# An attention and feed-forward block on 8 cores: the last quad's second half of queries first, ScalarE normalising batch 2, cos/sin spread in float32r pairs, row maxima in two-row transfers, new orders

### What is the reference?

```python
xn = _layernorm(x, axis=-1)                        # x: (16, 1024, 256) float32
# attention: 16 heads of 16
q, k = _rope(q, k)                                 # cos and sin of position x frequency
scores = jnp.einsum('bhtd,bhsd->bhts', q, k) / jnp.sqrt(jnp.float32(Dh))
scores = jnp.where(causal, scores, -jnp.inf)
probs = jax.nn.softmax(scores, axis=-1)
out = jnp.einsum('bhts,bhsd->bhtd', probs, v)
# feed-forward: base product plus 8 gated low-rank experts
result = jnp.einsum('bsd,od->bso', x, base_w) + base_b
lora_out = jnp.einsum('bsr,erd,bse->bsd', mid, lora_B, gating.astype(jnp.float32))
x = x + _L0_attn_ref(xn, ...) + _L0_ffn_ref(xn, ...)
```

### What does the change do?

- The last quad (7) takes the second half of its queries first: its maxima MAX.7.6 to 19, then its exponentials E.7.5 to 17, then MAX.7.0 to 5 and E.7.0 to 4. Its row maxima become two pieces (RM, MT and MR 8 and 9) where they were one. The output product that ends the kernel now takes the first half of the rows.
- The normalised rows of the second batch are made by ScalarE (scale and bias) and no longer by GpSimd; GpSimd computes the bias, minus mean times inverse deviation.
- The cos/sin rows are split into a float32r part (ScalarE, AH) and the rest (VectorE, AL), and each of the four spreading products is two float32r products instead of one float32 product. Their tiles lie elsewhere.
- The two rows of maxima of a quad's 64 partitions go in one transfer per partition half, where each row had its own: 2 transfers for a whole quad (4 before), 4 for a half (8 before). The transposed tile has 128 partitions (64 before) for a whole quad.
- The step orders of all engines and the table of banks are new. Code paths for a rotation shared by ScalarE and GpSimd are added, but no order uses them.

```diff
@@ -60,11 +60,27 @@
...
-PIECES = [(0, (0,)), (0, (1,))] + [(q, (0, 1)) for q in range(1, NQ)]
+PIECES = [(0, (0,)), (0, (1,))] + [(q, (0, 1)) for q in range(1, LASTQ)] + [(LASTQ, (1,)), (LASTQ, (0,))]
+LAST_HALVES = (1, 0)
+
+
+def region_order(q):
+
+    return list(range(E_FIRST[1], NREG)) + list(range(E_FIRST[1])) if q == LASTQ else list(range(NREG))
+
+
+def first_max(q):
+
+    return NMAX0 if q == LASTQ else 0
...
+def rows_of_piece(p):
+
+    return 16 * 2 * (PAIRS if len(PIECES[p][1]) == 1 else 1)
...
-    CS.0.3 CS.0.2 CS.0.0-1 T.0.0-1 V.0.0-1 QK.0.1 T.0.3 QK.0.0 T.0.2 V.0.3 V.0.2 QK.0.5 QK.0.3 QK.0.6 VB.0.0 QK.0.2 QK.0.4 GT.0.0 QK.0.7 F.0.0 F.0.2-3
...
-    MT.0.8 E.6.15 PV.6.5 E.6.16 PV.6.6 E.6.17 PV.6.7-8 E.7.0 PV.6.9 E.7.1-5 PV.7.0 E.7.6-7 PV.7.1 E.7.8-9 PV.7.2 E.7.10 PV.7.3 E.7.11-12 PV.7.4 E.7.13
-    PV.7.5 E.7.14 PV.7.6 E.7.15 SS.1.0 E.7.16-17 PV.7.7 SV.1.0 PV.7.8-9 O.1.2 SS.1.1 O.1.1 SV.1.1 O.1.0 LP.1.0
+    CS.0.1 CS.0.3 CS.0.2 T.0.1 CS.0.0 T.0.0 V.0.1 QK.0.0-1 T.0.2-3 V.0.0 QK.0.2-3 V.0.3 V.0.2 QK.0.7 QK.0.6 VB.0.0 QK.0.5 GT.0.0 QK.0.4 F.0.0 F.0.2-3
...
+    MT.0.8 E.6.11 PV.6.4 E.6.12 MAX.7.1 E.6.13 PV.6.5 E.6.14 MAX.7.2 E.6.15 PV.6.6 E.6.16 MAX.7.3 E.6.17 PV.6.7 E.7.5-6 PV.6.8-9 E.7.7 MAX.7.4 E.7.8-9
+    PV.7.3 E.7.10 MAX.7.5 E.7.11 PV.7.4 E.7.12 MT.0.9 E.7.13 PV.7.5 E.7.14-16 PV.7.6 E.7.17 PV.7.7 E.7.0-1 PV.7.8 E.7.2 PV.7.9 E.7.3-4 SS.1.1 PV.7.0
+    SV.1.1 PV.7.1-2 LO.1.0 SS.1.0 O.1.3 SV.1.0 O.1.2 LP.1.0
...
-    hi.1.0 T.1.2 E.0.0-1 V.1.0 hi.1.1 E.0.2 V.1.2 E.0.3-4 V.1.3 E.0.5-6 GE.1.0 E.0.7-9 hi.1.3 E.0.10-11 EV.0.0 E.0.12-13 GT.1.0 E.0.14-17 hi.1.2 E.1.0
...
+    AH.0.0 T.0.1 CS.0.2 CS.0.1 T.0.0 V.0.1 CS.0.0 CS.0.3 T.0.2-3 hi.0.0 V.0.0 V.0.3 V.0.2 hi.0.1 GE.0.0 GT.0.0 K0.0.0 hi.0.2 N.1.1 hi.0.3 N.1.0 K0.0.1
+    T.1.1 T.1.0 N.1.2 T.1.2 N.1.3 T.1.3 E.0.0-1 hi.1.0 E.0.2-3 V.1.0 E.0.4 V.1.3 V.1.1-2 hi.1.2 hi.1.1 E.0.5-7 GE.1.0 E.0.8-9 EV.0.0 E.0.10 GT.1.0
...
+    S.0.1 AL.0.0 S.0.0 N.0.1 N.0.0 S.0.3 S.0.2 N.0.3 N.0.2 QK.0.0-1 S.1.3 S.1.1 sum.0.0 QK.0.2-3 lo.0.0 sum.0.1 GL.0.0 GA.0.0 VB.0.0 lo.0.1 QK.0.7
...
+    MAX.7.1-5 RM.0.9 RC.6.0 MT.0.9 SS.1.1 SL.1.1 SS.1.0 SL.1.0 O.1.2-3 LA.1.0
...
-    R.0.0-1 R.0.3 R.0.2 MB.0.0 BJ.0.0 R.1.3 R.1.1 B.0.3 B.0.2 B.0.0 N.1.1 R.1.0 N.1.0 sum.0.2 B.0.1 R.1.2 sum.0.3 N.1.3 lo.0.2 B.1.3 N.1.2 lo.0.3
...
+    R.0.1 R.0.0 R.0.3 MB.0.0 R.0.2 R.1.1 BJ.0.0 B.0.0 B.0.3 B.0.1 R.1.3 sum.0.2 B.0.2 sum.0.3 R.1.0 R.1.2 lo.0.3 lo.0.2 sum.1.0 lo.1.0 B.1.2 B.1.1
...
 
-        angles = oc[0:DH, 0, :]
-        sel_angles = oc[0:DH, 1, 0:2 * P].rearrange("p (s n) -> p s n", n=P)
+        angles = pt[2][0:DH, :, :].rearrange("p a t -> p (a t)")
+        angles_hi, angles_lo = qs[SETS - 1][0:DH, 0, :], qs[SETS - 1][0:DH, 1, :]
+        sel_angles = ks[SETS - 1][0:DH, 0, 0:2 * P].rearrange("p (s n) -> p s n", n=P)
...
-            return q * NREG + r
+            return q * NREG + region_order(q).index(r)
...
-                n = PAIRS * HBLK * len(halves)
-                for c in range(HL):
-                    for a in range(2):
-                        row, rows = ROWS64 * a + STACK + c, mrow[p % 2][a * n:(a + 1) * n, c, :]
-                        if len(halves) == 2:
-                            sp.dma_start(qs[q % SETS][row:row + 1, :, :], rows).then_inc(rows_landed[p], 16)
-                        else:
-                            for k in range(PAIRS):
-                                sp.dma_start(qs[q % SETS][row:row + 1, k, halves[0] * HALF:(halves[0] + 1) * HALF], rows[k * HBLK:(k + 1) * HBLK, :]).then_inc(rows_landed[p], 16)
+                for a in range(2):
+                    rows = slice(ROWS64 * a + STACK, ROWS64 * a + MROWS)
+                    if len(halves) == 2:
+                        n = HL * PAIRS * BLK
+                        sp.dma_start(qs[q % SETS][rows, :, :].rearrange("c k t -> c (k t)"), mrow[p % 2][a * n:(a + 1) * n, 1, :]).then_inc(rows_landed[p], 16)
+                        continue
+                    n = HL * HBLK
+                    for k in range(PAIRS):
+                        at = (a * PAIRS + k) * n
+                        sp.dma_start(qs[q % SETS][rows, k, halves[0] * HALF:(halves[0] + 1) * HALF], mrow[p % 2][at:at + n, 1, :]).then_inc(rows_landed[p], 16)
 
 
...
-                    pe.wait_ge(angles_landed, 16)
-                nc.tensor.matmul(bank, sel_angles[:, table, :], angles[:, half * HALF:(half + 1) * HALF], start=True, stop=True).then_inc(signal["pe", "CS"], 1)
+                    pe.wait_ge(*made("AL", 0, 0))
+                cols = slice(half * HALF, (half + 1) * HALF)
+                nc.tensor.matmul(bank, fr(sel_angles[:, table, :]), fr(angles_hi[:, cols]), start=True, stop=False)
+                nc.tensor.matmul(bank, fr(sel_angles[:, table, :]), fr(angles_lo[:, cols]), start=False, stop=True).then_inc(signal["pe", "CS"], 1)
 
...
-                    i = HBLK + n
+                    i = LAST_HALVES[1] * HBLK + n
                     last = nc.tensor.matmul(bank[:, n // 2, n % 2 * D:(n % 2 + 1) * D], oc[:, k, i * P:(i + 1) * P], wout[:, k, :],
                                             start=(k == 0 and n % 2 == 0), stop=(k == KD - 1), skip_group_check=True)
                     if k == KD - 1 and n % 2 == 1:
                         last.then_inc(signal["pe", "LP"], 1)
                 if k == 0:
-                    last.then_inc(signal["pe", "O"], 1)
+                    last.then_inc(signal["pe", "LO"], 1)
...
+            def normalise(b, c):
+                wait_normalise(act, b, c)
+                for m in range(2):
+                    i = 2 * c + m
+                    last = nc.scalar.activation(xn[c % 2][:, m, :], x[b][:, i, :], ACT.Identity, bias=shift[:, i:i + 1], scale=rstd[:, i:i + 1])
+                last.then_inc(signal["act", "N"], 1)
...
+                elif kind == "AH":
+                    act.wait_ge(angles_landed, 16)
+                    nc.scalar.activation(fr(angles_hi), angles, ACT.Copy).then_inc(signal["act", "AH"], 1)
...
+
+            def angles_low():
+                dve.wait_ge(*made("AH", 0, 0))
+                nc.vector.tensor_tensor(fr(angles_lo), angles, angles_hi, ALU.subtract).then_inc(signal["dve", "AL"], 1)
...
-                both = pmax[:].rearrange("p a k i c -> p (a k) i c")[:, :, blocks, :]
-                dst = rmax[:, 0:2 * PAIRS * HBLK * len(halves)].rearrange("p (h i) -> p h i", h=2 * PAIRS)
-                nc.vector.tensor_reduce(dst, both, AX, ALU.max).then_inc(signal["dve", "RM"], 1)
+                if len(halves) == 2:
+                    src = pmax[:].rearrange("p a k i c -> p a (k i) c")
+                    n, m = 2, PAIRS * BLK
+                else:
+                    src = pmax[:].rearrange("p a k i c -> p (a k) i c")[:, :, blocks, :]
+                    n, m = QH, HBLK
+                dst = rmax[:, 0:HL * n * m].rearrange("p (h s i) -> p h s i", s=HL, i=m)
+                nc.vector.tensor_reduce(dst, src.unsqueeze(2).broadcast_to([P, n, HL, m, 2]), AX, ALU.max).then_inc(signal["dve", "RM"], 1)
 
             def max_parts(p):
 
                 dve.wait_ge(*done("pe", "MT", 0, p))
...
-                n = 2 * PAIRS * HBLK * len(PIECES[p][1])
-                rows, peak = mrow[p % 2], bank_of("MT", 0, p)[0:n, 0:P]
-                nc.vector.tensor_scalar(fr(rows[0:n, 0, :]), peak, -1.0, None, ALU.mult).then_inc(piece_steps, 1)
+                    dve.wait_ge(rows_landed[p - 2], rows_of_piece(p - 2))
+                halves = len(PIECES[p][1])
+                n = HL * QH * HBLK * halves
+                rows, peak, second = mrow[p % 2], bank_of("MT", 0, p)[0:n, 0:P], bqk[0:n, 6 - halves:7 - halves]
+                nc.vector.tensor_copy(fr(rows[0:n, 0, :]), peak).then_inc(piece_steps, 1)
                 dve.wait_ge(piece_steps, p + 1)
-                nc.vector.scalar_tensor_tensor(fr(rows[0:n, 1, :]), peak, -1.0, rows[0:n, 0, :], ALU.mult, ALU.subtract).then_inc(signal["dve", "MT"], 1)
+                nc.vector.scalar_tensor_tensor(fr(rows[0:n, 1, :]), rows[0:n, 0, :], second, peak, ALU.mult, ALU.subtract).then_inc(signal["dve", "MT"], 1)
 
...
                 pool.wait_ge(*made("S", b, c))
-                nc.gpsimd.tensor_tensor(rstd[:, blocks], veps[:, blocks], minus_half[:, blocks], ALU.pow).then_inc(signal["pool", "R"], 1)
-
-            def normalise(b, c):
-                wait_normalise(pool, b, c)
-                for m in range(2):
-                    i = 2 * c + m
-                    last = nc.gpsimd.tensor_scalar(xn[c % 2][:, m, :], x[b][:, i, :], mv[:, i, 0:1], rstd[:, i:i + 1], ALU.subtract, ALU.mult)
-                last.then_inc(signal["pool", "N"], 1)
+                if b == 0:
+                    nc.gpsimd.tensor_tensor(rstd[:, blocks], veps[:, blocks], minus_half[:, blocks], ALU.pow).then_inc(signal["pool", "R"], 1)
+                    return
+                nc.gpsimd.tensor_tensor(rstd[:, blocks], veps[:, blocks], minus_half[:, blocks], ALU.pow).then_inc(deviation_steps, 1)
```

(96 more changed lines are left out.)

60 lines of the change are left out of this document (33 added, 27 removed).

### What did one profiled run look like?

One profiled execution on the slowest core, in us unless ns is written; L12 is line 12 of the kernel. 1 busy time (PEld: TensorE's weight loads), 2 busy tenths in 40 slices (PEclk: granted clock), 3 DMA queues, 4 the chain that ended last, 5 costly groups with the idle time before them and its releaser, 6 DMA issues.

```text
span 331.4 us, 6173 instructions; the slowest of 8 cores (322.7 to 331.4 us)
## 1 busy us (share of the span) xinstructions
PE 309.2 (93%) x2337; PEld 175.9 (53%) x2337; DVE 236.6 (71%) x319; ACT 173.2 (52%) x203; POOL 116.9 (35%) x173
## 2 busy tenths in 40 slices
PE   5999999868989899999999999997999999989995
PEld 4466586533563576745445545434765455432374
DVE  4347897879986978797899888865599998800023
ACT  1134013111448525377767777884247668889710
POOL 5202299970480512402430414413122033045600
PEclk9999999999999989999999999999899999999899
DMA  7900763743718005830670573429056011212005
GB/s 165 277 28 22 207 173 82 210 127 94 168 33 162 0 2 109 170 141 7 144 175 7 113 123 98 116 48 175 22 117 110 2 43 31 67 32 58 16 2 190
DMA packets 23113, 32.02 MB, mean 97 GB/s; under 512 B 7404, under 2 KB 13164, under 8 KB 23084
## 3 DMA queue, kind: packets, MB, share of 16 engines
q1 hardware_dynamic: 22572, 30.84, 38.7%
q10 hardware_dynamic: 512, 0.79, 1.1%
HBM read 18.57 MB, written 10.60 MB: 88 GB/s over the span
## 4 chain that ended last, share of the span: by engine, by line
PE 56%; issue 9%; SPq 8%; POOL 7%; ACT 6%; DVE 6%; DMA 6%; DVEq 0%; ACTq 0%; POOLq 0%
PE psum L728 17%; PE psum L706 10%; PE psum L676 10%; ACT pt L824 5%; DVE pmax L947 4%; PE psum L573 4%; PE psum L633 4%; PE psum L683 3%; PE psum L619 3%; DMA bo<-bo_in_dram 2%; DMA sc<-rsum_dram 2%; POOL xn L1063 2%; SPq L453 2%; SPq L484 1%; POOL rot L337 1%
## 5 line engine op out<-in xcount | busy, mean ns | idle before, releaser
L947 DVE TENSOR_REDUCE pmax<-psum 128x2 f32<-128x1024 f32 (+3 forms) x160 | 172.2, 1113 | 29.6 <-PE psum L683 15.9
L824 ACT ACTIVATE pt<-psum 128x1024 f32<-128x1024 f32 x144 | 142.9, 1034 | 78.3 <-PE psum L706 76.6
L728 PE MATMUL psum<-pt,v_aug 128*17 128x512 f32 (+3 forms) x768 | 77.6, 492 | 1.4 <-ACT pt L824 1.2
L676 PE MATMUL psum<-ks,qs 48*128 48x512 f32 (+3 forms) x384 | 69.3, 387 | 3.4 <-ACT pt L824 1.4
L706 PE MATMUL psum<-qs,ks 50*128 50x512 f32 (+3 forms) x384 | 67.4, 391 | 3.8 <-ACT pt L824 1.2
L1086 POOL TENSOR_SCALAR_AFFINE_SELECT pt<-pt 128x256 f32<-128x256 f32 (+1 forms) x48 | 23.0, 482 | 101.0 <-ACT pt L824 100.5
L706 PEld LDWEIGHTS psum<-qs,ks 50*128 50x128 f32 x384 | 33.5, 186 | 42.6 <-ACT pt L824 14.7
L676 PEld LDWEIGHTS psum<-ks,qs 48*128 48x128 f32 x384 | 34.4, 185 | 36.6 <-issue 11.9
L1081 POOL TENSOR_SCALAR_AFFINE_SELECT pt<-pt 128x256 f32<-128x256 f32 x64 | 24.5, 406 | 35.8 <-ACT pt L824 35.7
L683 PE MATMUL psum<-maskr,identr 64*128 64x128 f32 (+1 forms) x384 | 35.5, 261 | 0.0
L683 PEld LDWEIGHTS psum<-maskr,identr 64*128 64x128 f32 x384 | 34.1, 187 | 2.0
(11 more groups left out here) (88 smaller groups left out, 222.1 us busy)
## 6 DMA issues: line engine op xcount, KB each, us to landing
parts_dram<-rot SPq DMA_DIRECT2D x16, 512.0 KB, 4.4
ks<-parts_dram SPq DMA_DIRECT2D x14, 256.0 KB, 4.9
qs<-parts_dram SPq DMA_DIRECT2D x14, 256.0 KB, 7.0
ks<-parts_dram SPq DMA_DIRECT2D x18, 128.0 KB, 3.6
x<-x_in_dram SPq DMA_DIRECT2D x8, 256.0 KB, 5.9
out_dram<-x SPq DMA_DIRECT2D x8, 256.0 KB, 2.2
qs<-parts_dram SPq DMA_DIRECT2D x14, 128.0 KB, 5.8
oc<-oev SPq DMA_DIRECT2D x56, 32.0 KB, 2.1
```

The source lines that it names most:

```text
L676: last = nc.tensor.matmul(bank[:, a, n * w:(n + 1) * w], fr(qset[rows, p, i * P:(i + 1) * P]), fr(kset[rows, p, key0:key0 + w]), start=(n ...
L728: last = nc.tensor.matmul(values_of(q, half)[32 * h:32 * h + VC, f:HALF], v_aug[b][:, jj, g * QH + h, :], src[:, a, at:at + HALF - f], sta ...
L824: nc.scalar.activation(pt_of(q, r)[:], bank_of("E", q, r), ACT.Exp, scale=SCORE_SCALE).then_inc(signal["act", "E"], 1)
L947: nc.vector.tensor_reduce(pmax[:, :, pairs[0]:pairs[-1] + 1, i, c], src, AX, ALU.max).then_inc(signal["dve", "MAX"], 1)
```

### How fast was the old version?

| what | value |
|---|---|
| time, median of 3 runs | 331.18 us (330.99 to 331.56) |
| the profiled execution: its own time | 333.18 us |
| its span on the slowest core (core 1) | 331.4 us |
| spans of the 8 cores | 322.7 to 331.4 us |
| TensorE busy | 309.2 us (93%) |
| VectorE busy | 236.6 us (71%) |
| ScalarE busy | 173.2 us (52%) |
| GpSimd busy | 116.9 us (35%) |
| reduction of the scores, VectorE | 172.2 us, x160 |
| exponentials, ScalarE | 142.9 us, x144 |
| normalising rows on GpSimd, second batch | x8 |
| granted clock of TensorE in 40 slices | 0.9 or more, 0.8 in three of them |

### Faster or slower?

Run time went down by 2.6%.

The changed kernel takes 322.88 us (median of 4 runs, 320.43 to 323.74) where the kernel before takes 331.15 us. The ratio is 0.9736, with a 95% interval from 0.9682 to 0.9790: 2.6% faster. Some executions of any of these kernels fall into a slower state, in which the cores of one die, sometimes of both, show a lower granted clock; all times and ratios here are of the others. Each ratio is to runs of the kernel before that were measured along with it.

A forecast was written before the change was run, and what follows sets the result against it. The prediction took TensorE as the bound, busy for 309.2 of 331.4 us. It gave 331.2 - 3.5 - 2.0 - 1.5 + 0.8 as 325.4 us, with a range from 321.5 to 330.5 us.

The forecast's parts named there:

- the two gains there: Before about 80 us: float32r spreading products at the start, 3.5 us off; ScalarE normalising the second batch, 2.0 us off.
- the part given back: Across the kernel: extra small steps and gaps opening elsewhere were set against the gains, costing 0.8 us.
- The start: Four cos/sin spreading products ahead of the transposes: float32r pairs shorten their 7.19 us; 3.5 us off, which should stay off.
- The second batch's rows: Second batch's stage: ScalarE normalises in about a third of GpSimd's time; 2.0 us of TensorE's gaps go.
- The end: Last quad, 300 to 310 us: second half first lets some exponentials run under the remaining maxima; 1.5 us off.

### Why was the prediction right?

It forecast 325.4 us in a range from 321.5 to 330.5, faster with a chance of 0.84. The kernel took 322.88 us, against 331.15. Direction and range held, and so did the mechanisms named for the first 90 us; the sizes did not: the two gains there were forecast too small in sum and the part given back far too small, and these errors partly made up for each other, which is luck. The sum itself was added up wrongly: 331.2 - 3.5 - 2.0 - 1.5 + 0.8 is 325.0 us and not 325.4, a gain of 6.2 us. The measured gain was 8.3 us.

**The main cause.** Two parts of the change are enough for the measured gain: the cos/sin rows spread in float32r pairs, and ScalarE in place of GpSimd for the rows of the second batch. Put into the kernel before, with its old orders, they gave a ratio of 0.9731 (0.9695 to 0.9766); the whole change gives 0.9736 (0.9682 to 0.9790). With the pairs alone it was 0.9856 (0.9782 to 0.9929). By these ratios the pairs are worth 1.4%, about 4.8 us, and the move to ScalarE another 1.25%, about 4.1 us; each is known to 0.7 or 0.8% only. Both work ahead of the first product with the values, which as the median of the 8 cores starts at 96.7 us before, at 89.6 us with the two parts and at 89.7 us in the changed kernel. They are not the only way to a gain: with both taken out of the changed kernel a ratio of 0.9858 is left, and that product then starts at 96.8 us, so what is left is gained behind it.

**The start: 3.5 us forecast, near in the old orders, but it did not stay in the new ones.** Four float32 products of 512 columns kept TensorE for 7.19 us ahead of the first transposes on the core that set the time. As float32r pairs they take about half: with the pairs alone in the kernel before, the eight products run from 7.20 to 10.97 us on a core like it, which is 3.4 us less. The first projection on the slowest core moved from 21.29 us to 16.31; with the float32 product alone put back it moved to 19.40. The forecast said that this gain would stay. In the old orders it did (the pairs alone gave about 4.8 us, between 2.4 and 7.2 by the interval, of which the products explain the 3.4). In the new ones, putting the float32 product back made the first product with the values 2.5 us later and the kernel 0.3% slower, about 1 us.

The cores do not start alike. Before the change three cores (1, 4 and 7) took 7.19 us for the eight records and the other five 3.8 to 4.0. A 512-column float32r record started every 0.43 us on core 7 of the changed kernel (512 columns in 0.43 us: the 1.2 GHz level) and every 0.23 us on core 0 (the 2.4 GHz level). The granted clock reads 1.00 in that stretch on the cores with the slow records, so it is the records' spacing that shows the level. The Trainium skill, "TensorE: Matmul & The Clock Gate", section "Wait — 56ns, not 53.3ns?", gives 426.7 ns from start to start at 512 columns at 1.2 GHz and 215.7 ns at 2.4 GHz; the trace agrees at the lower level, and its 0.23 us are some 5% above the Trainium skill's figure. At the high level the pairs save less, about 1.9 us (2.1 us where float32 took 3.8 to 4.0). The longest span before was of a core that started slowly, so the metric probably saw the larger saving.

**The second batch's rows: 2.0 us forecast, about 4 measured in the old orders.** The mechanism was right: GpSimd worked through its queue all but without a pause from 39 to 70 us, and TensorE waited 2.75 us for transposed rows at its end. Three lines of core 1 before the change show the way from one to the other:

```profile
67.67 2.35 POOL L337 TENSOR_TENSOR rot<-rot 128x1024 f32<-128x1024 f32 x1
...
70.06 1.06 ACT L806 ACTIVATE rot<-rot 128x1024 fp32r<-128x1024 f32 x1 [5.56 <-POOL rot L337]
71.02 0.58 ACT L791 ACTIVATE xnT<-psum 128x512 f32<-128x512 f32 x1
```

ScalarE copies the transposed rows only behind a step that waits for a sum of GpSimd, and the eight blocks of normalising stood in GpSimd's queue ahead of that sum. So what the move took away is a place in a queue; the normalised rows themselves were done at 65.4 us. ScalarE takes 590 ns a block against GpSimd's 1218, half and not the third that was forecast, and TensorE's idle time in that stage (45 to 80 us) fell from 4.4 to 1.5 us (medians of the 8 cores, old orders, both parts). The Trainium skill, "GPSIMD Engine Reference", section "3.1 Elementwise — side-by-side cycle accounting", has an addition of two inputs of 2048 float32 elements at 2293 ns on VectorE and 4497 ns on GpSimd, a ratio of 1.96. The trace agrees for that form: an operation of 128x1024 with two inputs took 1225 and 2352 ns, 1.9 times. For the normalising, with one tensor input and two scalars, a block took VectorE 407 ns and GpSimd 1218, 3.0 times.

What the forecast left out is what followed the gap. These are three lines of core 0 before the change, and its window from 60 to 90 us (the length, the busy time of TensorE and of the other engines, and then the granted clock, 0.89):

```profile
64.68 0.50 PE L676 MATMUL psum<-ks,qs 48*128 48x512 f32 x2
67.92 2.48 PE L573 MATMUL psum<-xnT,wqk 128*128 128x512 f32 x4 [2.73 <-ACT xnT L791]
...
72.45 2.93 PE L573 MATMUL psum<-xnT,wqk 128*128 128x512 f32 x3
```

```profile
60.00:90.00 30.00, 26.98 (x122) 14.65 (x122) 24.66 (x32) 7.61 (x12) 13.08 (x11) 0.89 0.54 121
```

After the 2.73 us of idling the projection records took close to twice their usual time (three in 2.93 us, where four take 1.88 to 1.98), and over these 30 us the granted clock was 0.89: an estimate from it is 11% of 30 us, 3.3 us, more than the gap itself. In the kernel before, 5 of 8 cores showed 0.94 or less there, and with the pairs alone in it 3 of 8 (0.83 to 0.94) and a fourth 0.98; in the kernels in which ScalarE normalises (the changed one, the one with both parts in old orders, and the changed one with the float32 product or the last quad's old order put back) all 32 cores showed 1.00. In the changed kernel with both parts undone, and in the one with GpSimd's normalising alone put back, one core of eight fell to 0.89. So the gap seems to have had a second price, paid by some cores. In the profile of the kernel before it did not fall on the slowest core: that one had a gap of the same length and a clock of 1.00 over the same 30 us. No run idled TensorE on purpose at that point, so the link between gap and clock is read from profiles, not isolated. And as with the start, the gain did not stay in the new orders: with GpSimd's normalising put back there, the idle time of the stage came back (4.0 against 1.6 us), the first product with the values was 3.3 us later, and the kernel was 0.1% slower, which is nothing within the intervals.

**The end: 1.5 us forecast, not shown as a gain of its own.** With the last quad's old order alone put back the kernel took 327.06 us, 3 us more by the ratios, but in an order that was joined from two and idled 1.4 us more between 120 and 280 us, where neither of the two does by itself. The kernel before with the two parts kept the old last quad and was as fast as the whole change. What was shown is that the last quad, the two-row transfers and the new orders together, without the two parts, give a ratio of 0.9858 (0.9794 to 0.9922), about 4.7 us. The transfers were not run by themselves. For a whole quad they replace four issues of about 0.57 us by two of about 0.68 us, so about 1 us of issuing is saved a quad; what that is worth in time is open.

**What was given back: 0.8 us forecast, far too little.** The two parts alone give 2.7%, the rest alone 1.4%, and all together 2.6%: 1.5% of the time, about 5 us, is counted twice or lost again (each ratio is known to about half a per cent). That is the term of the sum that failed, and it hid that the parts had been sized too small. Little of it is the same idle time closed twice: TensorE's gaps between 45 and 120 us (medians of the 8 cores) are 6.9 us before, 4.0 with the two parts, 4.7 with the rest alone, and 1.9 with all. Each alone closes 2.9 and 2.2, together 5.0, so this explains about 0.2 us.

The profiles show where more of it lies. Here are the means of the 8 cores: the start of the first product with the values, the rest of the span behind it, and the granted clock from 90 to 175 us.

| kernel | first product with the values | rest of the span | granted clock, 90 to 175 us |
|---|---|---|---|
| before | 97.5 us | 228.1 us | 0.998 |
| two parts alone | 89.8 us | 227.7 us | 0.995 |
| changed, both parts undone | 96.8 us | 224.7 us | 0.995 |
| changed, GpSimd normalising | 93.2 us | 224.6 us | 0.995 |
| changed | 89.4 us | 226.9 us | 0.965 |

Up to that product the savings add up: 7.6 and 0.7 us alone, 8.1 together. Behind it they do not: 0.4 and 3.4 us alone, but 1.2 together, so 2.6 us are lost there. And there the granted clock of the changed kernel is below 1.00 on 7 of its 8 cores; 3% less over these 85 us is 2.6 us, an estimate from the table. Within its one profile the rest of the span goes with it: 225.1 us on the core at 1.00, 225.1 to 225.7 on the three at 0.98, 226.7 at 0.96, and 228.4 to 230.6 on the three at 0.94, which also have the three longest spans. Windows of busy time from 145 to 175 us show the same, core 4 of the changed kernel and then core 0 with the normalising put back:

```profile
145.00:175.00 30.00, 29.16 (x261) 15.16 (x253) 23.51 (x26) 18.84 (x21) 5.65 (x14) 0.89 0.41 98
```

```profile
145.00:175.00 30.00, 29.12 (x295) 15.57 (x293) 26.81 (x31) 21.85 (x24) 7.67 (x19) 1.00 0.46 109
```

TensorE is busy for 29.1 us in both, but gets through 261 matmuls at a granted clock of 0.89 and 295 at 1.00. This is also how, in the profiles, the kernel with the normalising put back, 3.7 us late at its first product with the values, ended only 1.4 us behind the changed one (means of the spans 317.7 and 316.3 us). But it is one profile of each kernel. Over all runs used the mean granted clock of the whole span is 0.988 in the changed kernel, 0.992 with the normalising put back, 0.991 with the two parts alone and 0.985 both before and with the two parts undone, by which the clock would account for 0.3% of the 1.5%, about 1 us. So the clock is a part of the remainder; why it fell was not tested, and the rest of it stays open.

### What carries over to other kernels?

A product with a 0/1 matrix in float32 can be split into a float32r part and its remainder, and costs TensorE about half (3.8 us where float32 took 7.19); it pays where TensorE sets the pace and the two splitting operations fit ahead of it. Taking work off a helper engine that runs without a pause just ahead of a TensorE wait can be worth more than the wait's own length (here about 4 us against 2.75 in the old orders, though only 0.1% in the new), and some cores ran at a lower granted clock behind such a wait. And parts of a change have to be tried both ways, alone in the old kernel and undone in the new one: here undoing either part cost 0.3% or less, undoing both 1.2%, and both together in the old kernel were worth all of it.
